# Routed experts of a transformer layer: other pieces gathered in an expert's first and last blocks, and places without a token skipped

## What was changed

In the index table the piece number q is replaced by 3 - q and the divisor 6 by 4. With n blocks of an expert, piece q of the next expert was gathered in block floor(q n / 6) of the expert and is now gathered in block floor((3 - q) n / 4):

| blocks of the expert | before: q0, q1, q2, q3 in block | after: q0, q1, q2, q3 in block |
|---|---|---|
| 2 | 0, 0, 0, 1 | 1, 1, 0, 0 |
| 3 | 0, 0, 1, 1 | 2, 1, 0, 0 |
| 4 | 0, 0, 1, 2 | 3, 2, 1, 0 |

The order in which one block issues its pieces stays 0 to 3. Besides, the gather of activations (from the third routed block on) and the addition to the output get a bound of 1023 on their index, so that places without a token move nothing; their rows of `hg` keep what an earlier block or stage left there, and what is computed from it goes nowhere.

```diff
--- before.py
+++ after.py
@@ -922,7 +922,7 @@
         rg.up()
         e.tensor_sub(t["fst"][:, :], t["iob"][:, :], t["fst"][:, :]).then_inc(rg.h, 1)
         e.wait_ge(rg.h, rg.up())
-        e.tensor_scalar(t["fst"][:, :], t["fst"][:, :], 6.0, None, ALU.mult).then_inc(rg.h, 1)
+        e.tensor_scalar(t["fst"][:, :], t["fst"][:, :], 4.0, None, ALU.mult).then_inc(rg.h, 1)
         rg.up()
         e.tensor_tensor(d4, over_x("nbr", 4), over_b(t["io4"][:, :], 4), ALU.mult).then_inc(rg.h, 1)
         e.wait_ge(rg.h, rg.up())
@@ -930,7 +930,7 @@
         e.wait_ge(rg.h, rg.up())
         e.tensor_scalar(m4, d4, 0.0, None, ALU.is_ge).then_inc(rg.h, 1)
         e.wait_ge(rg.h, rg.up())
-        e.scalar_tensor_tensor(d4, d4, 6.0, m4, ALU.is_lt, ALU.mult).then_inc(rg.h, 1)
+        e.scalar_tensor_tensor(d4, d4, 4.0, m4, ALU.is_lt, ALU.mult).then_inc(rg.h, 1)
         rg.up()
 
         e.tensor_scalar(t["eg"][:, :], t["eb"][:, :], 128.0, 128.0 + SKIP, ALU.mult, ALU.add).then_inc(rg.h, 1)
@@ -1337,7 +1337,7 @@
     e.iota(t["c30"][:, :], [[-1, 8]], base=30, channel_multiplier=0, allow_small_or_imprecise_dtypes=True)
     e.memset(t["cu"][0][:, 0:4], 0.0)
     e.memset(t["cu"][1][:, 0:4], 0.0)
-    e.iota(t["io4"][:, :], [[1, 4]], base=0, channel_multiplier=0, allow_small_or_imprecise_dtypes=True)
+    e.iota(t["io4"][:, :], [[-1, 4]], base=3, channel_multiplier=0, allow_small_or_imprecise_dtypes=True)
     e.iota(t["io8"][:, :], [[NE * P, 8]], base=0, channel_multiplier=1, allow_small_or_imprecise_dtypes=True)
     e.iota(t["srcA"].bitcast(U32)[:, :].rearrange("p (t x) -> p t x", x=2)[:, :, 0], [[P, 8]], base=0,
            channel_multiplier=1)
@@ -1350,6 +1350,8 @@
         n = min(2 ** x, NR - 2 ** x)
         e.tensor_scalar(t["pw2"][:, 2 ** x:2 ** x + n], t["pw2"][:, 0:n], float(2 ** 2 ** x), None,
                         ALU.mult).then_inc(s["g_id"] if x < 4 else s["g_p2"], 1)
+
+    lim, lim_dn, lim_tok = e.to_reg(NE * 512 - 1), e.to_reg(NE * 256 - 1), e.to_reg(NTOK - 1)
 
     def give(i):
 
@@ -1363,10 +1365,9 @@
         else:
             e.indirect_dma_start(out=d["out"][:, :],
                                  out_offset=bass.IndirectOffsetOnAxis(ap=t["tki"][:, i - 8:i - 7], axis=0),
-                                 in_=t["eo"][i % 2][:, :], in_offset=None,
+                                 in_=t["eo"][i % 2][:, :], in_offset=None, bounds_check=lim_tok, oob_is_err=False,
                                  compute_op=ALU.add).then_inc(ld[f"eo{i % 2}"], 16)
 
-    lim, lim_dn = e.to_reg(NE * 512 - 1), e.to_reg(NE * 256 - 1)
 
     def ahead(r):
 
@@ -1406,11 +1407,16 @@
         n = i + 2
         if 8 <= n < NB:
 
-            if i >= 8:
+
+            rows = bass.IndirectOffsetOnAxis(ap=t["tki"][:, n - 8:n - 7], axis=0)
+            if i < 8:
+                e.indirect_dma_start(out=t["hg"][n % 2][:, :], out_offset=None, in_=d["hd"][:, :],
+                                     in_offset=rows).then_inc(ld[f"hg{n % 2}"], 16)
+            else:
                 e.wait_ge(s["t_hT"], 2 * (i - 8) + 2)
-            e.indirect_dma_start(out=t["hg"][n % 2][:, :], out_offset=None, in_=d["hd"][:, :],
-                                 in_offset=bass.IndirectOffsetOnAxis(ap=t["tki"][:, n - 8:n - 7], axis=0),
-                                 ).then_inc(ld[f"hg{n % 2}"], 16)
+                e.indirect_dma_start(out=t["hg"][n % 2][:, :], out_offset=None, in_=d["hd"][:, :],
+                                     in_offset=rows, bounds_check=lim_tok, oob_is_err=False,
+                                     ).then_inc(ld[f"hg{n % 2}"], 16)
         if 8 <= i + 1 < NB:
 
             b = i + 1 - 8
```

## What the kernel has to compute

```python
h = _rmsnorm(layernorm(x), rms_weight)
ht = h.reshape(-1, d)
probs = softmax(ht @ router_w)
topv, topi = jax.lax.top_k(probs, 2)
topv = topv / jnp.sum(topv, axis=-1, keepdims=True)
w_dense = zeros((t, 8)).at[arange(t)[:, None], topi].set(topv)
g = einsum('td,edf->tef', ht, w_gate)        # w_gate, w_up: 8 x 2048 x 1024
u = einsum('td,edf->tef', ht, w_up)
eo = einsum('tef,efd->ted', silu(g) * u, w_down)
moe = einsum('te,ted->td', w_dense, eo)
sh = silu(ht @ sw_gate) * (ht @ sw_up) @ sw_down
return (moe + sh).reshape(b, s, d)           # and x is added
```

## Where the time went without the edit

| | before |
|---|---|
| time, median of 3 | 1660.51 us (1658.7 to 1660.88) |
| the profiled execution's own time | 1650.17 us |
| span of the page's core | 1647.4 us |
| spans of the cores | 1627.5 to 1648.5 us |
| PE busy | 1322.4 us, 80% |
| POOL busy (issues the gathers) | 530.0 us, 32% |
| q0, the queue of GpSimd's DMAs | 208.86 MB, 73.6% of 16 engines |
| chain that ended last, by line | DMA sb<-rgu,ixg 23%; PE L493 16%; PE L527 8% |

### Its profile

One profiled execution on the slowest core, in us unless ns is written; L12 is line 12 of the kernel. 1 busy time (PEld: TensorE's weight loads), 2 busy tenths in 40 slices (PEclk: granted clock), 3 DMA queues, 4 the chain that ended last, 5 costly groups with the idle time before them and its releaser, 6 DMA issues.

```text
span 1647.4 us, 23554 instructions; the slowest of 8 cores (1627.5 to 1648.5 us)
## 1 busy us (share of the span) xinstructions
PE 1322.4 (80%) x8034; PEld 676.1 (41%) x8189; DVE 437.4 (27%) x807; ACT 557.0 (34%) x639; POOL 530.0 (32%) x544
## 2 busy tenths in 40 slices
PE   2699879999999889979799587785977967466885
PEld 1254225666566545434344243342433423222332
DVE  5363982222221246613311011110110110000111
ACT  5355847888889422221011011110111111111110
POOL 5061971221010322300403244342542543223341
PEclk9899999999999999999999798897997988778898
DMA  9667679998989997696456979888888797989883
GB/s 242 136 156 109 90 103 111 116 113 99 165 116 156 134 223 206 191 185 110 77 90 174 171 141 219 139 212 146 146 211 143 139 227 135 222 146 237 137 204 51
DMA packets 67333, 252.42 MB, mean 153 GB/s; under 512 B 36840, under 2 KB 40952, under 8 KB 49016
## 3 DMA queue, kind: packets, MB, share of 16 engines
q0 software_dynamic: 56832, 208.86, 73.6%
q1 hardware_dynamic: 10392, 42.06, 8.1%
HBM read 1019.96 MB, written 80.26 MB: 668 GB/s over the span
## 4 chain that ended last, share of the span: by engine, by line
PE 47%; DMA 30%; POOL 6%; issue 6%; DVE 4%; ACT 4%; another core or an unknown queue 2%; DVEq 0%; ACTq 0%; POOLq 0%; SPq 0%
DMA sb<-rgu,ixg 23%; PE PS L493 16%; PE PS L527 8%; PE PS L344 6%; PE PS L326 5%; PE PS L236 4%; PE PS L316 3%; ACT A_T L1103 3%; DMA W<-wkvdT 2%; DMA dw<-sdn 2%; PE PS L404 2%; POOL sb L1377 1%; POOL K L1284 1%; POOL K L1285 1%
## 5 line engine op out<-in xcount | busy, mean ns | idle before, releaser
L493 PE MATMUL PS<-sb,hTr 128*128 x1442 | 364.0, 412 | 179.4 <-DMA sb<-rgu,ixg 177.1
L493 PEld LDWEIGHTS PS<-sb,hTr 128*128 128x128 bf16 x1472 | 152.7, 104 | 379.1 <-issue 237.6
L1103 ACT ACTIVATE A_T<-PS,ebias 128x1024 bf16<-128x1024 f32 x256 | 265.4, 1112 | 54.9 <-PE PS L326 52.9
L1377 POOL DMA_INDIRECT sb<-rgu,ixg x176 | 174.5, 991 | 320.7 <-PE PS L493 266.7
L1141 ACT ACTIVATE t<-PS 128x512 f32<-128x512 f32 x62 | 37.0, 597 | 603.2 <-PE PS L493 566.6
L976 DVE TENSOR_TENSOR a_tm<-t,PS 128x512 bf16<-128x512 f32 x62 | 42.6, 687 | 497.6 <-ACT t L1141 491.3
L527 PE MATMUL PS<-dd,aT 128*128 128x512 bf16 x713 | 166.8, 384 | 8.6 <-DMA dd<-dnb,ixd 7.3
L344 PE MATMUL PS<-V,A_T 128*128 128x129 bf16 x2048 | 164.1, 220 | 10.7 <-DVE AO L681 9.5
L344 PEld LDWEIGHTS PS<-V,A_T 128*128 128x128 bf16 x2048 | 137.9, 98 | 75.9 <-issue 20.1
L326 PE MATMUL PS<-q,K 128*128 128x512 bf16 x470 | 142.7, 378 | 11.2 <-issue 5.8
L1275 POOL DMA_DIRECT2D dnb<-rdn x128 | 63.0, 493 | 250.1 <-DMA dnb<-rdn 248.2
(11 more groups left out here) (233 smaller groups left out, 1275.5 us busy)
## 6 DMA issues: line engine op xcount, KB each, us to landing
dnb<-rdn POOLq DMA_DIRECT2D x128, 256.0 KB, 8.9
x_in<-x_perm SPq DMA_DIRECT2D x16, 1024.0 KB, 8.0
x_ot<-x_perm SPq DMA_DIRECT2D x8, 1024.0 KB, 10.3
gu<-sgu POOLq DMA_DIRECT2D x8, 1024.0 KB, 16.7
out<-x_ot SPq DMA_DIRECT2D x8, 1024.0 KB, 9.5
out<-eo POOLq DMA_DIRECT2D x8, 1024.0 KB
WoT<-woT POOLq DMA_DIRECT2D x1, 6144.0 KB, 43.6
sb<-rgu POOLq DMA_DIRECT2D x3, 2048.0 KB
```

The costliest lines, as they stand in the source:

```text
L493: mm = e.matmul(PS0[:, b0 + n * 512:b0 + (n + 1) * 512], tok[:, kk * P:(kk + 1) * P], w, start=(kk == 0), stop=(kk == 15))
L1103: e.activation(t["A_T"][g % 4][:, :], PS0[:, (g % 2) * 1024:(g % 2 + 1) * 1024], AF.Exp, bias=t["ebias"][:, h:h + 1], scale=SCL).then_inc( ...
L1377: e.indirect_dma_start(out=k.sb[:, side - SB0:side - SB0 + 16384].bitcast(BF16), out_offset=None, in_=d["rgu"][:, :], in_offset=bass.Indir ...
```

## Measured

New time over old: 0.9388, so faster.

The changed kernel takes 1556.12 us (median of 4 runs, 1553.75 to 1563.22) against 1659.61 us of the kernel before on the same chip (1650.81 to 1660.88): ratio 0.9388, 95% interval 0.9347 to 0.9429, so about 102 us less. The forecast was 1590 us. In some executions one die shows a lower clock and takes some per cent longer; the times and ratios here are of executions without that, and where a profile has it, the rows shown are of the other die.

What follows compares the result with a forecast made beforehand. Gathers of gate and up were taken to set the pace in the routed blocks, with DMA partly idle. 60 us from filling idle time plus 20 from skipped places, less 10, gave 1660 - 70 = 1590 us, between 1550 and 1630.

Steps and rivals of the forecast that it cites:

- What bounds the stage: Routed blocks: TensorE waits 171.1 us for gathers of gate and up, while the DMA engines aren't full all that time.
- 60 us from filling the idle time: Seven changes of expert: idle DMA behind first bursts and in last blocks, 13 us per three- or four-block expert, some 60 us.
- 10 us for dearer transfers: Gathers under the new table: DMAs kept busier may get slower on shared memory, so 10 us is taken off the gain.
- 20 us from the skipped places: Activations and additions of 896 of 2944 places: up to 75 us of DMA, much of it not counting, so 20 us.
- The strongest way to the other side: Seven expert changes: pieces 0 and 1, gathered last, delay first matmuls and down weights 5 us each; about 1695 us; slower 0.05.

## Looking back

### Why the time fell, and what the prediction had right and wrong

The main cause: the queue that gathers the experts' weights sets the pace of the last 750 us and stood idle for 126 us of them (median of the cores); the new table alone leaves it idle for 42 us, and its DMA share up to 1480 us is 1.00 on core 4 where it was 0.88. Alone the table takes 3.8% off, 64 us of 1660. That the queue is the longer of the two works is seen in its busy time: 652 us with the table alone (median of the cores), against 23 blocks x 22.1 us = 508 us if no block waited (22.1 us from one such block to the next on core 2 before, 1086.64 to 1108.70). The second cause is less to move: skipping the 896 places of 2944 that hold no token takes 2.1% off alone (35 us, 26 to 43 by its interval) and another 38 us on top of the table. The two together measured 6.1%, 102 us. Against the forecast of 70 us, the 32 us more are 14 from the table (64 instead of 50) and 18 from the skip (38 instead of 20).

**What bounds the stage: right.** It was said that TensorE waits for the gathers and that the DMA engines still aren't full. Core 2's waits for gathers fell from 171.1 to 89.1 us, and with the new table alone the DMA engines were full up to 1480 us. Here is core 4 before around its two gaps, one behind each burst of gathers (stretch; length; busy us of PE, PEld, DVE, ACT, POOL; granted clock, DMA share, GB/s):

```profile
1240.00:1250.00 10.00, 5.74 (x16) 2.15 (x16) 0.00 (x0) 0.00 (x0) 2.00 (x2) 0.66 0.94 199
1250.00:1260.00 10.00, 10.00 (x57) 4.90 (x56) 1.80 (x3) 2.11 (x3) 4.95 (x5) 1.00 0.36 54
1260.00:1270.00 10.00, 10.00 (x57) 4.93 (x56) 1.71 (x2) 2.14 (x2) 4.77 (x5) 1.00 1.00 159
1270.00:1280.00 10.00, 6.59 (x40) 3.24 (x38) 1.11 (x2) 0.60 (x1) 6.76 (x7) 1.00 1.01 211
1280.00:1290.00 10.00, 8.30 (x27) 3.40 (x28) 0.69 (x1) 1.51 (x2) 1.04 (x2) 0.66 0.75 157
1290.00:1300.00 10.00, 10.00 (x57) 4.88 (x55) 1.71 (x2) 2.14 (x2) 4.81 (x5) 1.00 0.59 171
```

The rows at 0.36 and at 0.75 and 0.59 are the two gaps: 6.4 us, and 2.5 + 4.1 = 6.6 us. In both PE works 8.3 to 10 of 10 us: the wait is over, little or nothing is left to move, and the next pieces are asked for only further on in the block. By the program a block waits for every gather that the block before issued, also for pieces of the next expert, which it doesn't multiply by. A kernel that waits only where it needs the piece was not run.

**60 us from filling the idle time, less 10 for dearer transfers: near in size (50 against 64 measured), partly by luck, and wrong in its arithmetic.** By the profiles the table removed 84 us of idle time and not 60 (on core 4 some 70 of them up to 1480 us, the rest in the last blocks), and dearer transfers took back some 31 us and not 10; the two errors pull against each other. The prediction priced the two gaps of an expert separately and added them. Changing only the divisor, so that the last block gathers too, measured 0.9985; changing only the order of the pieces, so that a block asks for 0 and 1 before it stops for 3, measured 1.0015. Each alone gives nothing; together they give 3.8%. The rows suggest why. With the reversed order alone the early gap closed and the queue then stood at a share of 0.04 for 10 us in a block whose gathers moved nothing; with the divisor alone the last block had its piece, and the share lay at 0.60 to 0.89 for 40 us because each piece was asked for late in its block, behind the stop. So the gain seems to need both, something outstanding in every block and a request ahead of every stop. With the table kept but all requests moved behind the eighth of a block's twelve groups of matmuls, the kernel took 1.0276 times the time of before: an even share of pieces in each block doesn't pay by itself, and the moment of asking decides. How much of that loss is due to empty requests that came late as well, for which the next block also waits, wasn't separated.

**10 us for dearer transfers: right in kind, too small.** A megabyte took 4.93 us of queue time before, 5.17 us with the table alone and 5.09 us in the changed kernel (medians of the cores). Over core 4's 129 MB the first step is 129 x 0.24 = 31 us of queue time with the table alone; over the changed kernel's 118 MB it is 118 x 0.16 = 19 us. So of the 84 us of idle time that the table removed, a good third went into slower transfers, and 53 us are left, near the 64 us measured. The 11 us between them may be the chips': the two profiles are of different chips, on which the kernel before took 1659.61 and 1670.96 us, and the ratio is of one chip. The prediction gave shared memory as the reason for dearer transfers; no run shows the reason.

**20 us from the skipped places: the term that was mis-sized.** It measured 35 us alone and 38 us on top of the table. The upper bound, 75 us, came from dividing 1.5 MB by 139 GB/s, a rate read in a stretch where the DMA was busy for 0.74 of the time. By the queue's own price (4.93 us of busy time a MB) it is 11 MB x 4.93 = 54 us. The fraction was then taken too low, a quarter; the queue idles only 17 us more with the skip alone (143 against 126), so most of the saving comes through. With the rows of activations gathered again the kernel took 0.9436 against 0.9388: about 30 of the 38 us are the additions, and the share of the activations is some 8 us, give or take 9.

**The strongest way to the other side: seen, but cheap.** It was that pieces 0 and 1, gathered last, would hold up the next expert's first block and its down weights. Blocks do stop at their very start now, for piece 0 (ahead of 1320.71 us on core 2, where PE works 10.00 and 6.95 us of the two stretches of 10 us from 1300 us on), but the queue works through that stop (DMA share 1.06 and 0.98 in these two), so it puts no transfer off. TensorE's wait for the down weights, 6.2 us before on core 2, is absent after. The stops would have cost time only if the queue had run dry in them.

**The clock, which the prediction left out, follows and doesn't lead.** The mean granted clock of the cores was 0.921 to 0.926 before and is 0.946 to 0.954 now. In the rows above it is 1.00, the upper of the two levels (2.4 GHz), where PE worked through the stretch, and 0.66, between the levels, in two of the three in which it stopped or had just stopped (the third, 6.59 of 10 us busy, is at 1.00); with less time stopped, the mean is higher. The mean routed gate and up matmul took 411 to 416 ns on the cores before and 401 to 406 ns after, which over 1472 of them is about 15 us of busy time. That isn't where the time came from: with the divisor alone it took 402 to 408 ns and the kernel was no faster (0.9985), and with the whole new table and no skip it took 408 to 417 ns and the kernel was 64 us faster. Why the mean differs so is open.

### What to carry to other kernels

Where a queue of transfers sets the pace, read its share of busy time in stretches of 5 to 10 us, not over the whole stage: 0.88 on average hid two gaps an expert, and each came where the consumer was released and the next request stood further down its program. Look for an order in which every block has something to gather and its requests are out before it stops; here each half of that gave nothing alone. So test schedule changes in pairs, because closing one gap may only move it. Padding rows are moved like real ones until their index says skip; what they are worth is estimated from their bytes at the queue's busy price, taken from busy time and not from elapsed time, as an upper bound (54 us here, of which 35 to 38 came back).

### What the runs showed of the hardware

- A transfer got dearer as the queue got fuller: 4.82 us a MB with the queue idle for 193 us, 4.88 at 143, 4.93 at 126, 5.09 at 66, 5.17 at 42 (medians of the cores). The other three lie near this line but not all on it: 4.98 and 5.04 at 119, 5.08 at 57. The profiles are of three chips. The Trainium skill, "HBM Reference", Specifications (TRN2), gives about 358 GB/s as a core's share when both cores of a pair stream. An estimate by the tiles' sizes with the table alone is 187 MB read and 24 MB written in memory (28 pieces of 4.2 MB of f32, 33.6 MB of down weights, 12 MB of activations, 24 MB of output read and as much written) in 664 us of busy time, 318 GB/s, so a limit near that share would fit; no run here shows the memory's part by itself.
- An indirect gather whose indices all lie beyond the bound moves nothing and still takes 0.99 us of GpSimd to issue, as a full one does: of the 176 issues of gate and up gathers on a core only 28 move a piece, and all 176 took 984 to 1031 ns (medians 990 and 990 ns, core 2 before and core 3 after).
- Indices beyond the bound cut the bytes as counted: the queue moved 208.86 MB on each core before and 197.86 MB with the skip alone, against 896 places x 12288 B = 11.0 MB worked out. With the activations gathered again it moved 201.53 MB, 3.67 MB more, which is 896 x 4096 B.
